# Second layer norm from a residual kept on chip, its subtractions shared between VectorE and GpSimd

## The edit

The residual stays in SBUF, in 16 tensors of 128 x 2048 fp32 (`r1`, eight for each half, each a group `g` of four tiles), and is still stored to HBM, by one transfer for a group. It is not read back. The layer norm works in place on whole groups. In the second half ScalarE copies scale and mean times scale to two PSUM banks, VectorE does all eight multiplications with the scale from PSUM and three subtractions with the mean from PSUM, and GpSimd does the subtractions of groups 8, 9, 11, 12 and 14 from SBUF. Making step 0's `s2`, `s4` and step 1's `a11`, `a12`, `b` moves to between the projection and the second half's norm. TensorE does `a0` and `b1` of steps 0 and 1 ahead of the second half's group sums. The weight slots and the other buffers move to other addresses.

```diff
 def pos(k, m):
     if m == 0:
-        return {"a0": 1, "b1": 2, "c3": 3, "a2": 4, "a4": 5, "a5": 7, "c6": 8}[k]
+        return {"a0": 1, "b1": 2, "c3": 5, "a2": 6, "a4": 7, "a5": 8, "c6": 9}[k]
+    if m == 1:
+        return {"a0": 3, "b1": 4, "c3": 10, "a2": 11, "a4": 12, "a5": 14, "c6": 15}[k]
...
         def prog_sync(e):
...
-            def load_rr(m):
-                t, j = m // NHC, m % NHC
-                e.wait_ge(st_r1[m % 4], 16 * (m // 4 + 1))
-                if m >= 4:
-                    e.wait_ge(v_n2, m - 3)
-                e.dma_start(out=s_rr[m % 4][:],
-                            in_=d_y[j, :, t * 512:(t + 1) * 512]).then_inc(ld_rr[m % 4], 16)
             e.wait_ge(t_pv, 16)
             for n in range(4):
                 load_xo(n)
+            e.wait_ge(t_ot, 8)
             load_weights(0)
             for n in range(4, 2 * NHC):
                 load_xo(n)
                 if n == 24:
                     load_weights(1)
-                if n >= 36:
-                    load_rr(n - 36)
-            for m in range(28, 2 * NHC):
-                load_rr(m)
...
         def prog_vector(e):
...
+            def norm_mul(g):
+                t = g // 8
+                if t == 1 and g == 8:
+                    e.wait_ge(v_n2, 8)
+                    e.wait_ge(a_lc, 1)
+                e.wait_ge(a_rb, 8 * (g + 1))
+                e.wait_ge(st_r1[g % 8], 16 * (t + 1))
+                r4 = s_r1[t][g % 8][:].rearrange("p (c w) -> p c w", c=4)
+                e.tensor_mul(out=r4, in0=r4, in1=(s_rs2, bk[2])[t][:].unsqueeze(1).to_broadcast([128, 4, 512])).then_inc(v_m2, 1)
+
+            def norm_sub(g):
...
+                e.tensor_sub(out=xn[:, g % 4 * 2048:(g % 4 + 1) * 2048].rearrange("p (c w) -> p c w", c=4),
+                             in0=s_r1[t][g % 8][:].rearrange("p (c w) -> p c w", c=4),
+                             in1=(s_mr2, bk[5])[t][:].unsqueeze(1).to_broadcast([128, 4, 512])).then_inc(v_n2, 1)
...
-                if n >= 4:
-                    e.wait_ge(st_r1[n % 4], 16 * (n // 4))
-                    e.wait_ge(a_rb, 2 * (n - 4) + 2)
-                e.scalar_tensor_tensor(out=s_r1c[n % 4][:], in0=bk[n % 4][:], scalar=s_bo[:, j:j + 1],
+                e.scalar_tensor_tensor(out=r1_tile(n), in0=bk[n % 4][:], scalar=s_bo[:, j:j + 1],
                                        in1=s_xo[n % 4][:], op0=ALU.add, op1=ALU.add).then_inc(v_r1, 1)
...
+            norm_mul(7)
+            norm_sub(7)
+
+            e.wait_ge(v_n2, 8)
+            make_s2(0)
+            ln2_variance(1)
+            make_s4(0)
+            ln2_scale(1)
+            make_a11(1)
+            make_a12(1)
+            make_b(1)
+            for g in range(8, 16):
+                norm_mul(g)
+                if g in (10, 13, 15):
+                    norm_sub(g)
...
+            normed(e, 14)
+            normed(e, 15)
             for i in range(2):
                 w = slice(i * 4096, (i + 1) * 4096)
                 e.tensor_sub(out=s_t3[:, w], in0=s_b22[:, w], in1=s_b12[:, w]).then_inc(v_t2, 1)
...
         def prog_scalar(e):
...
             ln2_root(1)
+            e.wait_ge(v_r1, 2 * NHC)
+            e.wait_ge(v_l2, 6)
+            e.activation(out=bk[2][:], in_=s_rs2[:], func=AF.Identity, bias=0.0, scale=1.0).then_inc(a_lc, 1)
+            e.activation(out=bk[5][:], in_=s_mr2[:], func=AF.Identity, bias=0.0, scale=1.0).then_inc(a_lc, 1)
...
         def prog_tensor(e):
...
-            e.wait_ge(v_n2, NHC)
+            e.wait_ge(v_n2, 4)
+            e.wait_ge(v_r1, 2 * NHC)
+            a0(0)
             e.wait_ge(v_l2, 3)
             e.wait_ge(ld_grp, 32)
             group_sums(0, s_b11, s_b21, bk[6])
-            e.wait_ge(v_r1, 2 * NHC)
-            a0(0)
+            b1(0)
+            a0(1)
+            b1(1)
+            e.wait_ge(v_xg, 1)
+            e.wait_ge(v_b, 6)
+            zeros(bk[1], 0, 0, s_xg1).then_inc(t_p, 1)
+            zeros(bk[4], 1, 0, s_xg1).then_inc(t_p, 1)
             e.wait_ge(v_l2, 6)
             group_sums(1, s_b12, s_b22, bk[7])
-            b1(0)
...
         def prog_gpsimd(e):
...
-            for n in range(2 * NHC):
-                t, j = n // NHC, n % NHC
-                e.wait_ge(v_r1, n + 1)
-                e.dma_start(out=d_y[j, :, t * 512:(t + 1) * 512], in_=s_r1c[n % 4][:]).then_inc(st_r1[n % 4], 16)
+            for g in range(16):
+                t, j = g // 8, 4 * (g % 8)
+                e.wait_ge(v_r1, 4 * (g + 1))
+                if t == 1:
+                    e.wait_ge(st_r1[g % 8], 16)
+                e.dma_start(out=d_y[j:j + 4, :, t * 512:(t + 1) * 512].rearrange("j p w -> p j w"),
+                            in_=s_r1[t][g % 8][:].rearrange("p (j w) -> p j w", j=4)).then_inc(st_r1[g % 8], 16)
...
+            e.wait_ge(v_l2, 6)
+            for g in (8, 9, 11, 12, 14):
+                e.wait_ge(v_m2, g + 1)
...
+                e.tensor_tensor(out=xn[:, g % 4 * 2048:(g % 4 + 1) * 2048].rearrange("p (c w) -> p c w", c=4),
+                                in0=s_r1[1][g % 8][:].rearrange("p (c w) -> p c w", c=4),
+                                in1=s_mr2[:].unsqueeze(1).to_broadcast([128, 4, 512]),
+                                op=ALU.subtract).then_inc(p_n2, 1)
```

More of the change, by code:

```diff
@@ L69, in place_units @@
     for m in range(m0, m1):
+        made = []
         for u in MADE:
@@ L76, in place_units @@
             after[m, u] = p
-            busy.append((pos(PRODUCT[u], m), slot))
+            made.append((pos(PRODUCT[u], m), slot))
+        busy += made
     return place, after
-GU_PLACE, GU_FREE = place_units(0, NM, 2)
+GU_PLACE, GU_FREE = place_units(0, NM, 4)
 DN_PLACE, DN_FREE = place_units(NM, NST, 0)
@@ L142, in build_nc @@
         s_bo = const("bo_sb", 32, F32, 4)
-        s_eps = const("eps_sb", 1, F32, 4)
         s_mx = const("mx_sb", 32, F32, 4)
@@ L146, in build_nc @@
         s_sum = const("sum_sb", 32, F32, 4)
-        s_rs = const("rs_sb", 8, F32, 4)
-        s_ri = const("ri_sb", 8, F32, 4)
         s_grp = const("grp_sb", 128, BF16, 2)
-        s_msk = const("msk_sb", 2, F32, 4)
-        org = 18048
+        s_msk = const("msk_sb", 4, F32, 4)
+        s_eps = s_msk[:, 2:3]
+        org = 17856
         def at(name, kib, cols, dt):
@@ L172, in build_nc @@
         s_wo = at("wo_bf", 64, NHC * NDC * 128, BF16)
[L174 to L186, removed]
+        s_xo = [at(f"xo{i}", 190.5 + 2 * i, 512, F32) for i in range(4)]
+        s_r1 = [[at(f"r1_0_{g}", k, 2048, F32) for g, k in enumerate((0, 8, 16, 24, 48, 56, 128, 136))],
+                [at(f"r1_1_{g}", 64 + 8 * g, 2048, F32) for g in range(8)]]
+        s_r1b = [at(f"r1b{i}", 198.5 + i, 512, BF16) for i in range(4)]
+        s_r1q = [at(f"r1q{i}", 202.5 + i, 512, BF16) for i in range(4)]
+        s_rs2 = at("l2_rs", 164, 512, F32)
+        s_mr2 = at("l2_mr", 166, 512, F32)
+        s_xf1 = at("xg_f1", 198.5, 512, F32)
+        s_xh1 = at("xg_hi1", 200.5, 512, BF16)
+        s_xh2 = at("xg_hi2", 201.5, 512, BF16)
+        s_xfd = at("xg_fd", 202.5, 512, F32)
+        s_xhd = at("xg_hid", 204.5, 512, BF16)
         s_b11, s_t3, s_b12, s_b21, s_t1, s_b22, s_t4 = (at(n, 16 * i, 16 * 512, BF16) for i, n in enumerate(
@@ L190, in build_nc @@
         s_tt2 = at("t2", 32, 16 * 512, BF16)
[L191 to L200, removed]
+        s_row = [[at(f"row{r}_{i}", 112 + 8 * i + 4 * r, TOK, F32) for i in range(2)] for r in range(2)]
         s_s1, s_s2 = ([s_row[r][i][:, 0:512] for i in range(2)] for r in range(2))
@@ L203, in build_nc @@
         s_sg11, s_sg12, s_sg21, s_sg22 = (at(f"sg{i}", k, 512, F32) for i, k in enumerate(
-            (184.5, 192.5, 194.5, 196.5)))
-        s_hao = at("hao", 198.5, 7 * 512, BF16)
+            (114, 122, 124, 126)))
+        s_wsl = [at(f"wsl{i}", 128 + 4 * i, 2048, BF16) for i in range(NSLOT)]
+        s_a21 = at("a21", 164, 2048, BF16)
+        s_stg = [at("stg0", 168, 4096, U16), at("stg1", 176, 4096, U16)]
+        s_sz = [at(f"sz{i}", 184 + 2 * i, 512, F32) for i in range(2)]
+        s_bf = at("b_f", 188, 256, F32)
+        s_bh = at("b_h", 189, 256, BF16)
+        s_bw = [at(f"b_w{i}", 189.5 + 0.5 * i, 256, BF16) for i in range(2)]
+        s_gs = at("gs", 190.5, TOK, F32)
+        s_xg1, s_xg2, s_xgd = (at(n, 194.5 + i, 512, BF16) for i, n in enumerate(("xg1", "xg2", "xgd")))
+        s_hao = at("hao", 197.5, 7 * 512, BF16)
         s_h11, s_h12, s_h21, s_h22, s_ht3, s_ht2, s_ht4 = (s_hao[:, i * 512:(i + 1) * 512] for i in range(7))
@@ L209, in build_nc @@
         s_d21 = at("d21", 24.75, 1408, BF16)
[L210 to L221, removed]
+        s_ring = [at(f"ring{i}", k, 11 * 512, BF16) for i, k in enumerate(
+            [27.5 + 11 * i for i in range(7)] + [128, 188.5, 139, 150])]
+        s_gk = at("gk", 139, 4 * TOK, F32)
+        s_dgrp = at("dgrp_sb", 155, 512, F32)
+        s_xf = at("xs_f", 157, 512, F32)
+        s_xfe = at("xs_fd", 159, 512, F32)
```

(130 more changed lines are left out.)

## What the kernel has to compute

```python
x = x + _L0_attn_ref(_layernorm(x), Wqkv, bqkv, Wo, bo)   # last step: out @ Wo + bo
x = x + _L0_ffn_ref(_layernorm(x), gate..., up..., down...)

def _layernorm(x, axis=-1, eps=1e-5):
    m = jnp.mean(x, axis=axis, keepdims=True)
    v = jnp.var(x, axis=axis, keepdims=True)
    return (x - m) / jnp.sqrt(v + eps)
# ffn: weights dequantized, h = silu(x @ Wg.T) * (x @ Wu.T), result h @ Wd.T
```

## Baseline

| | before |
|---|---|
| median of 3 runs | 4356.23 us (4353.16 to 4454.67) |
| profiled execution | 4354.63 us, span of its slowest core 4353.1 us |
| PE busy | 4198.7 us, 96% |
| DVE busy | 2821.5 us, 65% |
| ACT busy | 588.0 us, 14% |
| POOL busy | 236.0 us, 5% |
| PE in 1025 to 1050 us | 9.20 us busy, granted clock 0.60 |
| PE in 1100 to 1150 us | 49.83 us busy, granted clock 1.00 |

### Profiler output for the unedited kernel

One profiled execution on the slowest core, in us unless ns is written; L12 is line 12 of the kernel. 1 busy time (PEld: TensorE's weight loads), 2 busy tenths in 40 slices (PEclk: granted clock), 3 DMA queues, 4 the chain that ended last, 5 costly groups with the idle time before them and its releaser, 6 DMA issues.

```text
span 4353.1 us, 53985 instructions; the slowest of 8 cores (4332.6 to 4353.1 us)
## 1 busy us (share of the span) xinstructions
PE 4198.7 (96%) x19224; PEld 1872.8 (43%) x19224; DVE 2821.5 (65%) x3225; ACT 588.0 (14%) x1008; POOL 236.0 (5%) x337
## 2 busy tenths in 40 slices
PE   6999999985999999999999999999999999999998
PEld 1444444432444444444444444444444444444443
DVE  6142001358878778877778877778766666667675
ACT  0000102341111111111111111111101111111111
POOL 0000000010000000000000000000001111111000
PEclk8999999997999999999999999999999999999999
DMA  7844555385333333333333333333368797888865
GB/s 127 126 61 71 76 74 87 111 244 156 117 113 114 114 107 114 116 113 117 114 104 117 114 113 128 107 104 124 115 201 210 157 224 172 209 203 194 219 179 114
DMA packets 134661, 585.57 MB, mean 135 GB/s; under 512 B 15296, under 2 KB 21472, under 8 KB 100608
## 3 DMA queue, kind: packets, MB, share of 16 engines
q0 software_dynamic: 47760, 232.05, 26.7%
q1 hardware_dynamic: 86640, 350.07, 25.2%
HBM read 523.73 MB, written 125.44 MB: 149 GB/s over the span
## 4 chain that ended last, share of the span: by engine, by line
PE 89%; DMA 6%; DVE 3%; issue 1%; ACT 1%; SPq 0%; POOL 0%; DVEq 0%; ACTq 0%; POOLq 0%
PE bank L1169 69%; PE bank L998 8%; PE bank L1021 5%; PE bank L1175 2%; DMA xo<-xin 1%; DMA ring<-hb_scr 1%; PE bank L1059 1%; PE bank L1096 1%; DMA rr<-y 1%; DMA y<-row 1%; PE bank L1182 1%; DMA x<-xin 1%; PE bank L1139 1%; PE bank L984 1%; PE bank L981 0%
## 5 line engine op out<-in xcount | busy, mean ns | idle before, releaser
L1169 PE MATMUL bank<-t,wsl 128*128 128x512 bf16 x5504 | 1245.6, 379 | 7.5 <-DVE t L628 4.8
L1169 PE MATMUL bank<-ring,dsl 128*128 128x512 bf16 x4816 | 1057.1, 380 | 15.4 <-DMA ring<-hb_scr 12.5
L1169 PE MATMUL bank<-b,wsl 128*128 128x512 bf16 x4128 | 921.6, 380 | 0.0
L1169 PEld LDWEIGHTS bank<-t,wsl 128*128 128x128 bf16 x5504 | 538.7, 98 | 658.6 <-issue 10.9
L1169 PEld LDWEIGHTS bank<-ring,dsl 128*128 128x128 bf16 x4816 | 471.7, 98 | 590.4 <-issue 27.9
L1169 PEld LDWEIGHTS bank<-b,wsl 128*128 128x128 bf16 x4128 | 404.6, 98 | 489.1 <-issue 3.9
L429 DVE SCALAR_TENSOR_TENSOR wsl<-stg,sz 128x2048 bf16<-128x2048 uint16 x258 | 582.3, 2284 | 0.0
L659 DVE TENSOR_TENSOR row<-bank,row 128x512 f32<-128x512 f32 x150 | 103.8, 692 | 477.7 <-PE bank L1169 218.8
L998 PE MATMUL bank<-x,w_bf 128*128 128x512 bf16 x1536 | 359.2, 390 | 21.8 <-DVE x L384 16.6
L442 DVE SCALAR_TENSOR_TENSOR dsl<-dstg,dsc 128x1408 bf16<-128x1408 uint16 (+4 forms) x288 | 305.5, 1107 | 0.8 <-DMA dstg<-dq 0.8
L908 ACT ACTIVATE row<-bank 128x512 f32<-128x512 f32 x150 | 89.6, 597 | 1267.4 <-PE bank L1169 1254.7
(11 more groups left out here) (138 smaller groups left out, 2865.5 us busy)
## 6 DMA issues: line engine op xcount, KB each, us to landing
stg<-guq SPq DMA_DIRECT2D x172, 1024.0 KB, 5.3
dstg<-dq SPq DMA_DIRECT2D x96, 704.0 KB, 6.8
y<-row POOLq DMA_DIRECT2D x128, 512.0 KB, 6.9
w_bf<-wqkv POOLq DMA_DIRECT2D x40, 1024.0 KB, 10.9
hb_scr<-hao POOLq DMA_DIRECT2D x43, 896.0 KB, 4.7
ring<-hb_scr POOLq DMA_DIRECT2D x21, 1408.0 KB, 15.0
sz<-gusz SPq DMA_DIRECT2D x86, 256.0 KB, 2.7
dstg<-dq SPq DMA_DIRECT2D x32, 640.0 KB, 6.7
```

Of the source, the lines that this page charges most:

```text
L1169: last = e.matmul(out=bank[:], lhsT=wslot(m, u)[:, j * 128:(j + 1) * 128], rhs=b[:, j * 512:(j + 1) * 512], start=(start and j == 0), stop ...
```

## A guess before measuring

TensorE was taken as the limit over the whole run, but not where the change acts; in the projection DMA was 98% busy. Savings of 24, 19 and about 8 us sum to 51, giving 4304 us, between 4280 and 4338.

## Timing with the edit

New time over old: 0.9901, so faster.

The changed kernel takes 4310.91 us as a median of four runs, the kernel before 4354.69 us in the same comparison: a ratio of 0.9901, 95% interval 0.9887 to 0.9916, so about 43 us saved. The profiled execution took 4310.17 us, the span of its slowest core is 4308.6 us.

A forecast was written before the change was run, and what follows sets the result against it.

The forecast's parts named there:

- The projection: From its first matmul at 822.7 us: without residual reads and the four-buffer wait, 155 us instead of 179, 24 us saved.
- The norm: VectorE's normalizing after the projection: 45 us instead of 64, 19 saved, if five GpSimd subtractions fit behind the multiplications.
- the earlier a11, a12 and b1 save about 8 of 33 us: From the end of the norm to step 1's steady products: operations moved earlier save about 8 of 33 us.
- The other side: GpSimd over 10 us a subtraction, slowing VectorE, and 1 MB transfers delaying loads of x: gains eaten up, about 4365 us.

## Afterwards

### Why the prediction was right in its direction and close in its size

The forecast was 4304 us, a saving of 51; measured is a ratio of 0.9901 (0.9887 to 0.9916), 43 us. **The main cause is that the residual is no longer read back from HBM.** With only those reads and their waits left out of the kernel before, the stretch from the projection to step 1 of the feed-forward part fell by 29.9 us, of the 44.2 us that the whole change takes off it on the slowest core (26.2 of 39.6 in the mean of the eight cores); the whole run fell by 12 to 29 us. With the reads put back into the changed kernel the time rose to 4317.7 us and the projection by 10.7 us. The second cause is GpSimd's share of the subtractions: with all of them on VectorE the norm took 53.9 instead of 43.9 us.

- The projection was forecast to fall from 179 to 155 us because DMA was full and reads would go. On the slowest core it fell from 180.5 to 159.4 us, in the mean of the eight cores from 171.5 to 155.8. The mechanism was right: in its second half TensorE now sets the pace (86.9 to 74.8 us in the mean, and 74.5 with the reads alone left out), and with the reads put back DMA ran at 97% and 287 GB/s again. The size was too large, 24 us against 21.1 on the slowest core and 15.7 in the mean, for two reasons. The term did not take apart the two halves: the first has no read-back in it, and waits of 9.8 and 20.0 us for x still stand there. And it started from the slowest core's 179 us, while the other seven took 165.3 to 175.4.
- The norm was to fall by 19 us, with eleven operations of about 2.3 us, five subtractions of GpSimd behind them, and 20 us of other work ahead. Measured: 19.6 us less (20.5 in the mean); 2.28 us an operation, 25.9 us for the stretch, 17.9 us ahead of it. GpSimd took 4.53 us a subtraction, within the bound of 4.6 that the sum needed. The Trainium skill (GPSIMD Engine Reference, section 3.1) has 4.50 us for an addition of this size, and the trace agrees.
- Those five fit only because VectorE took its second operand from PSUM, which the prediction did not argue, so as far as it goes this came out by luck. With both operands in SBUF the two engines took turns, a subtraction and its neighbour some 6.3 us each, and the kernel was about 20 us slower than the changed one. The Trainium skill ("SBUF — State Buffer", on who interferes with whom) states that a VectorE instruction with two SBUF inputs and a GpSimd instruction that reads SBUF exclude each other for a whole instruction. The trace agrees: 2.28 and 4.53 us alone, 5.93 to 6.46 together.
- The step that failed is the last one, "the earlier a11, a12 and b1 save about 8 of 33 us". The stretch from the sums to step 1 shrank by 3.5 us, from 33.5 to 30.0, on every core. VectorE's operations fill it to its end, and of the moved ones only `a11` and `a12` had lain in it, at 2.2 us each. The early products `b1` could take nothing off it: step 0's ran on TensorE while VectorE made the sums, and step 1's (16 matmuls, about 3.5 us) came behind the stretch. There the span became shorter by 1.4 us on the slowest core and by 6.2 in the mean, so the whole term measured 4.9 or 9.7 us. It can't be told closer, as that part of the span scatters. With the reads alone left out of the kernel before, which changes nothing there, it was 2.6 us shorter in the mean; and TensorE's waits there for blocks read back in the down projection came to 7.6 to 18.4 us, by core, before and after the change.
- The other side, a time near 4365 us by a slow GpSimd and by 1 MB stores that hold up x, did not come: GpSimd, at 4.53 us, did not reach half of the 10 us a subtraction that it asks for, and in the second half of the projection the chain goes through TensorE's matmuls and through no load of x.

### What to carry to other kernels

A round trip through HBM costs its bytes where DMA is full: putting the reads back cost 10.7 us, all in the projection, where the DMA engines then ran at 97%. It can cost as much again where they have slack, if it comes back through few small buffers into an engine that works in order: leaving the reads out of the kernel before took 11.6 us off a norm in which the DMA engines were some 57% busy. That the buffers are the reason is argued and not shown. Before work is shared between VectorE and GpSimd, look where VectorE's operands lie: one of them in PSUM made the sharing worth 10 us, and both in SBUF made it cost 10 us. The two copies to PSUM took ScalarE 0.60 and 0.58 us. And before a saving is read from the slowest core's trace, compare the other cores: the projection took 180.5 us on that one and 171.5 in the mean, while the norm and the sums of the changed kernel were alike on all eight.

### What the runs showed of the hardware

The time for which VectorE and GpSimd wait for each other is recorded as busy time of the engine that waits. With all operands in SBUF, a stretch of 25 us had VectorE 24.65 and GpSimd 20.51 us busy, hardly other than with PSUM (24.19 and 20.65), but with 8 records of VectorE instead of 15; the length of one operation, 6.3 instead of 2.28 us, tells, and the busy share does not. The stretch from 1000 to 1025 us (length, PE, PEld, DVE, ACT, POOL busy, clock, DMA share, GB/s), of the kernel with all operands in SBUF and of the changed kernel:

```profile
1000.00:1025.00 25.00, 8.72 (x24) 2.06 (x21) 24.65 (x8) 0.00 (x0) 20.51 (x4) 0.69 0.00 0
```

```profile
1000.00:1025.00 25.00, 15.44 (x51) 5.29 (x51) 24.19 (x15) 0.00 (x0) 20.65 (x5) 0.72 0.13 42
```
